# Another course of tasks with named banks, and causal score products of three banks interleaved

**Profile.** One profiled execution on the slowest core, in us unless ns is written; L12 is line 12 of the kernel. 1 busy time (PEld: TensorE's weight loads), 2 busy tenths in 40 slices (PEclk: granted clock), 3 DMA queues, 4 the chain that ended last, 5 costly groups with the idle time before them and its releaser, 6 DMA issues.

```text
span 352.6 us, 11457 instructions; the slowest of 8 cores (350.6 to 352.6 us)
## 1 busy us (share of the span) xinstructions
PE 332.0 (94%) x4586; PEld 254.7 (72%) x4586; DVE 298.6 (85%) x853; ACT 200.3 (57%) x363; POOL 130.9 (37%) x137
## 2 busy tenths in 40 slices
PE   8879988889999999899999999899999999899993
PEld 3566766776687758786788877776888777776871
DVE  4799998998898999969988799799788998778464
ACT  3957666364668827346587753344776673544640
POOL 5066786000486770000887630001887710000100
PEclk9989999999999999999999999999999999999997
DMA  7994000000000060011000013000000021010000
GB/s 196 282 301 108 3 3 2 5 2 2 2 3 2 1 164 5 3 30 35 0 3 2 3 32 79 3 2 2 2 3 3 3 58 52 31 33 2 2 2 30
DMA packets 5443, 13.15 MB, mean 37 GB/s; under 512 B 784, under 2 KB 1424, under 8 KB 5136
## 3 DMA queue, kind: packets, MB, share of 16 engines
q1 hardware_dynamic: 5392, 12.43, 13.0%
HBM read 8.18 MB, written 0.52 MB: 25 GB/s over the span
## 4 chain that ended last, share of the span: by engine, by line
PE 64%; DVE 26%; issue 5%; POOL 3%; ACT 1%; DVEq 0%; POOLq 0%; ACTq 0%
PE bank L1301 7%; PE bank L1177 7%; PE bank L1170 7%; PE bank L1269 6%; PE bank L1172 6%; PE bank L1171 6%; DVE bank L1013 4%; PE bank L1316 3%; DVE below L1034 3%; PE bank L1363 3%; PE bank L1289 3%; DVE scratch L1071 2%; PE bank L1401 2%; PE bank L1264 2%; PE bank L1162 2%
## 5 line engine op out<-in xcount | busy, mean ns | idle before, releaser
L778 POOL TENSOR_SCALAR ssc<-ss 128x8 f32<-128x8 f32 x32 | 12.7, 398 | 141.9 <-DVE ss L1078 141.3
L1013 DVE CUSTOM_DVE_ANT_0 bank<-bank,const_tables 128x128 f32<-128x128 f32 (+3 forms) x128 | 58.3, 528 | 0.8 <-PE bank L1224 0.8
L780 POOL TENSOR_TENSOR rnorm<-ssc,minus_half 128x8 f32<-128x8 f32 x32 | 53.9, 1683 | 2.7
L855 ACT ACTIVATE probs<-bank 128x512 f32<-128x512 f32 (+1 forms) x96 | 43.0, 536 | 7.0 <-PE bank L1273 6.8
L1269 PE MATMUL bank<-of_pair 64*128 64x384 f32 (+3 forms) x384 | 44.0, 347 | 0.0
L1301 PEld LDWEIGHTS bank<-Va,probs 128*64 128x64 f32 x1280 | 39.3, 138 | 4.8 <-issue 4.3
L1301 PE MATMUL bank<-Va,probs 128*64 128x65 f32 x1280 | 42.2, 224 | 0.0
L862 ACT ACTIVATE lprobs<-bank 128x512 f32<-128x512 f32 x32 | 17.4, 595 | 37.7 <-PE bank L1289 37.7
L1269 PEld LDWEIGHTS bank<-of_pair 64*128 64x128 f32 x384 | 30.8, 187 | 1.1
L892 ACT ACTIVATE scratch<-bank 128x512 f32<-128x512 f32 x32 | 19.4, 606 | 16.4 <-PE bank L1172 10.6
L1170 PE MATMUL bank<-Lqkv_hi,shifted_hi 128*128 128x512 f32 x48 | 23.1, 482 | 4.0 <-DVE Lqkv_lo L975 3.9
(11 more groups left out here) (148 smaller groups left out, 857.5 us busy)
## 6 DMA issues: line engine op xcount, KB each, us to landing
V_shifted<-Vf SPq DMA_DIRECT2D x4, 520.0 KB, 4.6
V_shifted<-Vf SPq DMA_DIRECT2D x4, 390.0 KB, 6.3
Wqkv_raw<-in_W_qkv SPq DMA_DIRECT2D x6, 256.0 KB, 7.6
Lqkv_raw<-in_wqkv SPq DMA_DIRECT2D x6, 256.0 KB, 9.5
x_res<-in_x SPq DMA_DIRECT2D x4, 256.0 KB, 2.9
rope_t<-in_rope SPq DMA_DIRECT2D x2, 512.0 KB, 7.0
Lw_raw<-in_w SPq DMA_DIRECT2D x2, 341.0 KB, 10.2
Wout_raw<-in_W_out SPq DMA_DIRECT2D x2, 256.0 KB, 8.5
```

What stands on the lines that cost most here:

```text
L780: g.tensor_tensor(rnorm[s][:, :], ssc[:, :], minus_half[:, :], ALU.pow).then_inc(rnorm_ready.sem, 1)
L855: psum.raise_read(a.activation(probs[j][:, at:at + n], psum.bank(i, task, (u, j))[:, 0:n], ACT.Exp, scale=float(HEAD) ** -0.5), i, task, ( ...
L1013: ins = v.tensor_tensor_reduce(psum.bank(i, task, (u, j))[:, at:at + n], psum.bank(i, task, (u, j))[:, at:at + n], future[:, SEQ - n:SEQ], ...
```

**Old kernel.**

| | before |
|---|---|
| time, median of 3 | 354.85 us (354.78 to 355.21) |
| the profiled execution | 354.75 us, span of its slowest core 352.6 us |
| VectorE / ScalarE / GpSimd busy | 85% / 57% / 37% |
| chain that ended last | TensorE 64%, VectorE 26%, issue 5%, GpSimd 3% |
| mean granted TensorE clock, by core | 0.987 to 0.998 |

**Computes.**

```python
xn = _layernorm(x, axis=-1)
x = x + attn(xn) + ffn(xn)         # x: (16, 512, 128), float32
...
# attn: 16 heads of 64, causal
qkv = x @ W_qkv + b_qkv
scores = jnp.einsum('bqhi,bkhi->bhqk', Q, K) / jnp.sqrt(jnp.float32(HEAD_SIZE))
mask = jnp.triu(jnp.full((S, S), -10000.0, dtype=scores.dtype), k=1)
probs = jax.nn.softmax(scores + mask, axis=-1)
vals = jnp.einsum('bkhi,bhqk->bqhi', V, probs)
return vals @ W_out + b_out
...
# ffn: 2 layers of a local transformer, 8 heads of 64, windows of 64
h = shift_token(x)
q, k, v = jnp.split(h @ wqkv, 3, axis=-1)
q = l2norm(q) * qs; k = l2norm(k) * ksc
q, k = rotary_xpos(q, k)
x = x + local_attention(q, k, v) @ wo
h = layernorm(shift_token(x)) * lg + lb
a, g = jnp.split(h @ w1 + b1, 2, axis=-1)
x = x + (a * gelu(g)) @ w2 + b2
```

**Change tried.** The course is another order of the same tasks, and each task now names the banks that it takes; the table of durations and the function that played it are gone. In `a_st` the three banks are no longer filled one after the other: the first products of the second bank come before the future keys of the first, and its last products come after all of the third. The future-key products of key tiles 1 and 3 become one with two blocks of 64 columns each, so a pair of heads has 12 such products where it had 16. Two waits are added for the order in which the shifted input may be read and rewritten.

```diff
-CAUSAL_USES = [(0, 512, [(0, 0)]), (512, 512, [(1, 0), (3, 384)]), (1024, 256, [(2, 0)])]
+CAUSAL_USES = [(0, 512), (512, 512), (1024, 256)]
...
-def played(order):
...
-norm s_qkv s_qkv xt f_first f_h s_first s_first a_proj s_qkv f_q f_v s_first f_v f_v s_qkv a_v s_qkv s_qkv f_k a_v a_v
-a_max a_proj a_v f_qt f_q a_neg f_v f_kt f_k a_st a_max a_proj f_qt f_q a_pv a_pv a_neg f_kt f_k a_st a_max f_qt f_q
-a_ot a_pv f_kt f_k s_out a_neg a_proj a_pv a_st f_qt a_v norm f_kt a_v f_max a_out a_ot f_first a_pv f_max a_pv f_st
...
-f_v f_kt f_k f_gate a_pv a_pv a_max f_up f_up f_qt a_proj f_up a_neg f_kt f_v f_v f_max a_st a_out f_max f_down f_st
-f_max a_v f_pv f_pv f_st f_max f_ot a_v f_pv f_pv f_st out a_ot f_ot f_pv f_pv f_st a_out f_ot f_pv f_pv a_pv a_max
-f_ot a_proj f_wo a_neg a_pv a_max f_mean a_st f_var a_neg a_ot a_pv a_pv f_rep a_st a_out a_ot f_gate a_pv a_pv f_up
-f_up f_up a_out a_ot f_down a_out out
+norm s_qkv s_qkv xt:0 f_first:1 f_h s_first s_first s_qkv f_q:2 s_first f_v:3 s_qkv f_v:4 a_proj:56 a_v:0 f_k:7 f_v:1
+a_v:3 a_max:240561 f_v:3 f_qt:7 f_q:2 a_v:3 a_proj:47 a_v:0 a_neg:5 f_kt:6 f_k:3 a_st:120564 a_max:712305 a_pv:6
+f_qt:4 f_q:7 a_proj:12 f_kt:3 f_k:0 a_neg:4 a_pv:5 a_max:673412 f_qt:0 f_q:5 a_ot:0 a_st:673412 f_kt:6 f_k:7 s_out
+a_pv:3 a_pv:5 a_neg:4 a_proj:12 a_st:607435 f_qt:1 norm f_kt:6 f_max:20 f_max:74 a_out:3 a_ot:5 a_pv:1 f_st:62 a_pv:0
+f_pv:7 f_pv:4 f_st:62 f_max:35 f_ot:1 f_first:0 f_pv:7 f_pv:4 f_max:62 f_st:31 f_ot:5 a_out:0 f_h f_pv:7 f_pv:4 s_qkv
+f_st:62 a_max:315074 f_ot:6 f_pv:2 f_pv:3 f_v:6 a_proj:15 f_v:0 f_v:7 f_ot:6 a_max:423017 a_neg:5 s_second s_qkv
...
+f_st:72 f_max:10 a_pv:4 a_pv:5 f_pv:3 f_pv:6 f_st:72 f_max:10 a_neg:4 f_ot:5 a_proj:36 f_pv:7 f_pv:2 f_st:14
+a_max:053672 a_out:1 a_ot:0 f_ot:4 f_pv:5 f_pv:3 f_st:64 a_st:721065 a_neg:4 f_ot:3 f_pv:7 f_pv:2 a_pv:1 f_ot:0
+a_out:6 f_up:5 f_up:4 f_wo:7 f_down:3 f_mean:2 a_pv:1 f_var:0 a_st:654732 out:1 f_rep:0 a_ot:6 a_pv:5 a_pv:4
+f_gate:732 f_up:1 f_up:0 f_up:6 a_out:5 a_ot:4 f_down:7 a_out:3 out:2
...
-    turns = {kind: iter(turns_of(kind)) for kind in STEPS}
-    return [next(turns[kind]) for kind in COURSE.split()]
...
-TAKEN = played(read_course())
+    words = [word.partition(":") for word in COURSE.split()]
+    turns = {kind: iter(turns_of(kind)) for kind, _, _ in words}
+    return [(next(turns[kind]), tuple(int(bank) for bank in banks)) for kind, _, banks in words]
+
+
+TAKEN = read_course()
...
-        ahead[k, 0:k % HEAD if k % HEAD else HEAD] = MASK_CAUSAL
+        ahead[k, :, 0:k % HEAD if k % HEAD else HEAD] = MASK_CAUSAL
...
+        ahead = ahead.rearrange("p (s n) -> p s n", s=2)
...
-                    j0, t0 = earlier(i, task, lambda t: t[0] == "f_v" and t[2] == TILES - 1)
-                    psum.wait_filled(act, j0, t0, "v")
+                    for read_by, last in (("f_v", "v"), ("f_k", "k")):
+                        j0, t0 = earlier(i, task, lambda t: t[0] == read_by and t[2] == TILES - 1)
+                        psum.wait_filled(act, j0, t0, last)
...
-                    for u, (_, _, uses) in enumerate(CAUSAL_USES):
-                        bank = psum.claims(pe, i, task, [(u, j) for j in range(2)], after if u == 0 else [])
-                        for n, (k, at) in enumerate(reversed(uses)):
+                    of_terms = ((0, 0), (1, 0), (0, 1))
+                    bank = {}
+
+                    def claim_banks(u):
+                        bank[u] = psum.claims(pe, i, task, [(u, j) for j in range(2)], [] if u else after)
+
+                    def minus_largest(u, k, at, start):
+                        for j in range(2):
+                            mm(bank[u][j][:, at:at + SEQ - k * P], minus_rows[HALF[j], :], max_rows[p % 2][HALF[j], k * P:SEQ],
+                               start=start, stop=False)
+
+                    def scores(u, k, at, term, start=False):
+                        of_k, of_q = of_terms[term]
+                        for j in range(2):
+                            mm(bank[u][j][:, at:at + SEQ - k * P], K[of_k][HALF[j], tile(k)], Q[of_q][HALF[j], k * P:SEQ],
+                               start=start, stop=False)
+
+                    def future_keys(u, tiles):
+                        for half in range(2):
+                            part = slice(half * HEAD, (half + 1) * HEAD)
                             for j in range(2):
-                                mm(bank[j][:, at:at + SEQ - k * P], minus_rows[HALF[j], :], max_rows[p % 2][HALF[j], k * P:SEQ],
-                                   start=(n == 0), stop=False)
-                        for of_k, of_q in ((0, 0), (1, 0), (0, 1)):
-                            for k, at in uses:
-                                for j in range(2):
-                                    mm(bank[j][:, at:at + SEQ - k * P], K[of_k][HALF[j], tile(k)], Q[of_q][HALF[j], k * P:SEQ],
-                                       start=False, stop=False)
-                        for n, (k, at) in enumerate(uses):
-                            for part in range(2):
-                                last = [mm(bank[j][:, at + part * HEAD:at + (part + 1) * HEAD], diagonal[HALF[j], part * P:(part + 1) * P],
-                                           ahead[HALF[j], :], start=False, stop=(n == len(uses) - 1 and part == 1)) for j in range(2)]
-                        for j in range(2):
-                            psum.raise_filled(last[j], i, task, (u, j))
+                                ins = mm(tiles_of(bank[u][j][:, :])[:, tiles, part], diagonal[HALF[j], half * P:(half + 1) * P],
+                                         ahead[HALF[j], 0:len(range(TILES)[tiles])], start=False, stop=(half == 1))
+                                if half == 1:
+                                    psum.raise_filled(ins, i, task, (u, j))
+
+                    claim_banks(0)
+                    minus_largest(0, 0, 0, True)
+                    for term in range(3):
+                        scores(0, 0, 0, term)
+                    claim_banks(1)
+                    scores(1, 1, 0, 0, True)
+                    scores(1, 3, 384, 0)
+                    future_keys(0, slice(0, 1))
+                    minus_largest(1, 1, 0, False)
+                    scores(1, 1, 0, 1)
+                    scores(1, 3, 384, 1)
+                    claim_banks(2)
+                    minus_largest(2, 2, 0, True)
+                    for term in range(3):
+                        scores(2, 2, 0, term)
+                    scores(1, 1, 0, 2)
+                    scores(1, 3, 384, 2)
+                    minus_largest(1, 3, 384, False)
+                    future_keys(1, slice(0, 4, 3))
+                    future_keys(2, slice(0, 1))
...
+                    if t == 0:
+                        shifted_ready.wait(pe, i, ("f_h", l), "h")
```

More of the change, by code:

```diff
@@ L74 @@
 RING = 8
[L77 to L133, removed]
@@ L138 @@
-HOP = {"pe": 0.2205, "act": 0.147, "dve": 0.2205, "pool": 0.294, "sp": 0.147}
-SPLIT_IN = {"s_qkv": 6, "s_first": 3, "s_second": 3}
+PARTS_OF = {"s_qkv": 6, "s_first": 3, "s_second": 3}
 def turns_of(kind):
@@ L151, in turns_of @@
                  "f_st": LPAIRS, "f_ot": LPAIRS, "f_up": len(HID_CHUNKS)}
-    if kind in SPLIT_IN:
-        return [(0, (kind, part)) for part in range(SPLIT_IN[kind])]
+    if kind in PARTS_OF:
+        return [(0, (kind, part)) for part in range(PARTS_OF[kind])]
     if kind[:2] == "s_":
@@ L162, in turns_of @@
     return [(i, (kind, l)) for l, i in layers]
-LAYERS = [(l, i) for l in range(DEPTH) for i in range(BATCH)]
 X_MARKS = {("xt",): "x", ("f_first",): "h"}
 LAYER_PIECES = (2, 0, 1)
-SPLITS_OF_LAYER = ("s_first", "s_second")
 LAST_UP = len(HID_CHUNKS) - 1
-def pair_before(i, kind, p, *rest):
-    return [(i, (kind, p, *rest), 0) if p >= 0 else (i - 1, (kind, p + PAIRS, *rest), 0)]
 def x_done(i):
     return ("f_first",) if i < BATCH - 1 else ("xt",)
[L182 to L215, removed]
-        "f_st": lambda: [(i, ("f_max", *at), 99)],
-        "f_wo": lambda: [(i, ("f_ot", at[0], LPAIRS - 1), 99)],
-        "f_mean": lambda: [(i, ("f_wo", *at), 99)],
-        "f_down": lambda: [(i, ("f_up", at[0], LAST_UP), 99)],
-        "f_var": lambda: [(i, ("f_mean", *at), 99)],
-        "f_rep": lambda: [(i, ("f_var", *at), 99)],
-        "f_gate": lambda: [(i, ("f_rep", *at), 99), (0, ("s_gate",), 99)],
-        "f_up": lambda: [(i, ("f_gate", at[0]), 3 + at[1])],
-        "xt": lambda: [(i, ("norm",), 99) if i < BATCH - 1 else (i, ("f_first",), 0), (i - 1, ("a_proj", PAIRS - 1), 1), (i - 1, ("a_v", PAIRS // 2 - 1, 1), 0)],
-        "out": lambda: [(i, ("f_down", DEPTH - 1), 99), (i, ("a_out", PAIRS - 1), 99), (BATCH - 1, ("xt",), 99)]}.get(kind, lambda: [])()
@@ L228, in holds @@
-def holds(kind, k):
-    return {("f_q", 1): [("f_k", 3)], ("f_k", 1): [("f_q", 3)], ("f_q", 2): [("f_k", 5)], ("f_k", 2): [("f_q", 4)],
-            ("f_q", 4): [("f_k", 6)], ("f_k", 5): [("f_q", 6)], ("f_q", 6): [("f_qt", 0)], ("f_k", 6): [("f_kt", 0)],
```

(76 more changed lines are left out.)

**Forecast.** TensorE was taken to bound the kernel, busy 332.0 us of a 352.6 us span. 354.85 us less 1.5 us of shorter work and 3 us of waits gave 350.4 us, range 346.5 to 355.5.

**Effect.** New time over old: 1.0063, so slower.

| | before | after |
|---|---|---|
| time, median of 5 | 354.86 us (354.78 to 355.35) | 357.26 us (356.41 to 357.80) |
| ratio to before | | 1.0063 (95% interval 1.0052 to 1.0075) |
| profiled execution | 354.75 us, span 352.6 us | 357.26 us, span 355.1 us |
| granted clock, by core | 0.987 to 0.998 | 0.983 to 0.987 |

The change made the kernel slower by 2.4 us. For the kernel before that number is 352.5 us on either chip; for the changed one it is 354.5 us.

What follows compares the result with a forecast made beforehand.

Steps and rivals of the forecast that it cites:

- the way to the other side: Score task: second bank filled last, exponentials about 0.5 us later, reaching products with V in most tasks; 358 us; slower outcomes 0.16.
- the longer wait: Head: first attention projection behind local products fills a 2.7 us wait, opens a longer one before first query product; little won.
- shorter work, 1.5 us: TensorE, 16 causal score tasks: wider future-key products and hidden weight loads, about 1 us each, counted as 1.5 us for both.
- the four wider products: Second score bank: four replace eight future-key products with the same columns, saving 0.07 us a task at most, about 1 us.
- hidden weight loads: Score task: a bank's products placed behind another's hide some loads behind 128-column products; up to 0.07 us a task, another 1 us.
- a third of 9.0 us of waits, 3 us: TensorE idle: waits for split weights (3.9 us), local outputs (2.8 us) and normalized keys (2.3 us); a third of 9.0 us goes.

**Why the prediction was wrong.**

The forecast was 350.4 us, 1.5 us from a shorter score task and 3 us from fewer waits, with 358 us named as the way to the other side. It came out at 357.26 us, 2.4 us slower. The step that failed is that both gains were counted whole, with no cost set against them: neither for the changed moments at which the score task hands its banks on (2.8 us) nor for the clock behind the longer wait in the head (2.3 us).

**The main cause.** The score task, which forms the causal scores of a pair of heads in three pairs of banks, no longer fills these one after the other: the second pair is complete after the third one's score products, and under the new order of tasks this costs 2.8 us. With the banks filled in sequence again, and all else of the change kept, the slowest of cores 4 to 7 took 351.7 us instead of 354.5 us; with the old score task whole the time was 354.37 us instead of 357.26 us. The second bank is complete about 0.4 us later, ScalarE pauses between the first and second pair of exponentials, and the next tasks that want these banks wait: the row-maximum tasks took 16.9 us together where they take 15.3 us. These 1.6 us are the largest part; the turning of the row maxima took 0.4 us and the local keys 0.2 us more. The third pair of banks is claimed 0.5 us earlier besides, and no run separates that from the late second pair. The loss is bound to the new order of tasks. Under the old order the new score task changed the time from 354.85 to 355.23 us only: the row-maximum tasks took 1.9 us more there too, but TensorE met waits soon after that it would have had anyway (those for the normalized keys fell from 2.3 to 1.0 us).

**The second cost, the clock in the head.** The new order moves the first attention projection behind the local ones, and TensorE stands for 3.99 us before its first local query product, where the kernel before had two waits of 1.22 and 2.68 us. The forecast saw the longer wait and said that little is won there; it left out what the granted clock does after it. In the profiled execution of the changed kernel every core has 6.8 us at 1.2 GHz within its first 50 us, before it was 3.4 us on five cores, 6.8 us on one and none on two. With 16 spare products in the gap, which compute nothing, the time is 354.92 us, 2.3 us less. By the Trainium skill, TensorE: Matmul & The Clock Gate, section "What's actually happening", the default is the throttled state and activity lifts it; the trace agrees, as the spare products kept the granted clock at 1.00 between 12 and 20 us, where it was 0.57 without them. The two costs touch: four of the eight cores of the changed kernel have the second half of their 6.8 us between 43.9 and 48.1 us, and with the old score task, or with the banks in sequence, no core has that stretch. That may be why the two remedies together gave 4.2 us of span and not 2.1 + 2.7 us, which was not tested. It does not explain the main cause away: with the spare products in place, and among cores that had no half clock in their first 50 us, those with the new score task took 351.3 to 352.1 us and those with the old one 349.2 to 349.7 us.

**Step "shorter work, 1.5 us".** The median task did get shorter by about as much as forecast, but the parts of the sum were wrong and the gain did not last. I gave half to the four wider products that push future keys down, in place of eight: they saved nothing, with them the task has the same median of 2.79 us. The other half went to hidden weight loads: interleaving took the median to 2.68 us, 0.11 x 16 = 1.8 us (that hidden weight loads are the reason is not shown). But in sum over the 16 tasks only 0.3 us was left, since some then stalled inside: one at 45.9 us took 3.43 us, with a wait for the row maxima before the third pair of banks at 48.26 us, where it took 3.03 us with the banks in sequence. By the Trainium skill, the same page, section "Wait — 56ns, not 53.3ns?", a product's cost at full clock is its columns at the clock and about 2.5 ns more; by that, four products with the columns of eight save at most some 10 ns, an estimate, and the trace agrees in that no saving shows. The 512-column projections start 0.23 us apart in the traces, though, where that rule gives 0.216 us.

**Step "a third of 9.0 us of waits, 3 us".** The three kinds of wait that I named, for the split weights, the local outputs and the normalized keys, did fall, from 9.0 us to 4.0 + 0.9 + 1.8 = 6.7 us. What failed is that nothing was set against it: waits for the exponentials cost TensorE 2.3 us more, for outputs of the causal attention 1.9 us more, for normalized queries 1.2 us and for row maxima 0.8 us that were not there before. Its idle time as a whole rose by 2.6 us. The waits for queries (1.2 us) and most of those for the outputs (1.8 of 2.2 us) are there with the old score task too, so they belong to the order. That the order itself is good shows when both costs are off: 350.3 us of span against 352.5 us before. Part of that is the clock, as the kernel before was never run with its own gaps filled: two of its cores, which had no half clock in the head, took 350.6 and 350.8 us, against 349.2 to 349.7 us. So at an equal clock the order is worth about 1.3 us (350.7 - 349.4, an estimate), and not 3 us.

**The rival named.** The forecast's own way to the slower side was that the second bank is filled late and holds up the products with V, for 358 us. The suspect was right, at 0.5 us a task (about 0.4 us measured), and the path was not. The products with V hardly changed (0.1 us over 32 tasks); the lateness was felt by the row-maximum tasks, which were waiting for the banks. So the 357.26 us came near the 358 us in part by luck: the half clock, which that rival left out, makes up 2.3 us of the loss. The forecast gave every slower outcome together 16 chances in 100 and did not follow which task takes a score bank next.

**What to carry to other kernels.**

A product order that saves time on its own engine also changes when each bank is handed on. Price it by the moment of each hand-over and by who takes the bank next, not by the task's length: 0.11 us saved per task turned into a 2.8 us loss. Try an order of tasks and a new task body one without the other as well, since either half here was within 0.5 us of the old time and the two together were 2.4 us slower. Before a task is moved out of a gap on TensorE, look at the granted clock behind the gap; here 16 spare products, which compute nothing, were cheaper than the half clock by 2.3 us.

**What the runs showed that I had not expected.**

Halving the number of narrow products of the second bank while keeping their columns was worth nothing, in 16 tasks with a median of 2.79 us. The price of the half clock can be read within one execution of the kernel before: the two cores that never left full clock in the head took 350.6 and 350.8 us, the five that had 3.4 us at the half clock 352.5 or 352.6 us (the one with 6.8 us took 351.9 us, so the price is not in proportion). The time saved by the spare products (2.3 us) is about two thirds of the 3.4 us that 6.8 us at half clock can cost at most. And a fixed choice of banks was worth 1.0 us (358.22 against 357.26 us) with the very same order of tasks.
